# First cross attention: the second spread of the queries issued by ScalarE instead of the SyncE queue

## The diff under test

The helper that issues the six transfers from `QD` to `QP` takes the engine as an argument. The first half is still issued by SyncE at the same place. The second half is no longer issued by SyncE ahead of the load of batch 3; ScalarE issues it, after its wait for the written parts (`qw`, 96) and ahead of the first batch's probabilities. SyncE's own wait for `qw` at 96 goes away. What waits for the spread queries (`ldq1`, VectorE's expansion of batch 2) is the same.

```diff
+    def spread(eng, lo, hi, sem):
+
+        for r, part in enumerate((0, 0, 0, 1, 1, 2)):
+            eng.dma_start(QP[16 * r:16 * r + 16, :, lo:hi], QD[part][:, lo:hi].rearrange("(w i) s -> i w s", i=16)).then_inc(sem, 16)
+
...
-            def spread(lo, hi, sem):
-
-                for r, part in enumerate((0, 0, 0, 1, 1, 2)):
-                    sp.dma_start(QP[16 * r:16 * r + 16, :, lo:hi], QD[part][:, lo:hi].rearrange("(w i) s -> i w s", i=16)).then_inc(sem, 16)
...
             sp.wait_ge(s["qw"], 48)
-            spread(*SPANS[0], s["ldq0"])
+            spread(sp, *SPANS[0], s["ldq0"])
             stack(0, 0, 1)
             pieces(1)
             for g in range(2):
                 spill(1, 1, g)
                 stack(1, 1, g)
-            sp.wait_ge(s["qw"], 96)
-            spread(*SPANS[1], s["ldq1"])
             load(3, 1)
             step(0, 0, True, True)
...
             act.wait_ge(s["qw"], 96)
+            spread(act, *SPANS[1], s["ldq1"])
             probs(0, 0, 0)
```

## The program it belongs to

```python
x = x + _L0_xattn_ref(_layernorm(x), ctx_1024, ctx_1024, mask_BxS2_ik0, Wq, bq, Wk, bk, Wv, bv, Wo, bo)
# x: (32, 64, 128)   ctx_1024: (32, 1601, 128)   16 heads of 8
# inside: q = x Wq + bq, k = ctx Wk + bk, v = ctx Wv + bv,
#         softmax(q k^T / sqrt(8) + mask) v, then Wo and bo
...
```

## Baseline

| what | value |
|---|---|
| median of 3 runs | 3107.29 us (3104.6 to 3109.1) |
| profiled execution: its own time | 3106.74 us |
| profiled execution: span | 3105.0 us |
| mean granted TensorE clock | 0.96 of full speed |
| TensorE matmul busy | 2835.4 us (91%) |
| VectorE / ScalarE / GpSimd busy | 1989.1 / 1480.3 / 1905.7 us |
| DMA over the span | 233.13 MB, mean 75 GB/s |

### Its profile

How to read it: one execution, slowest core, us unless ns; L and a number is a source line. 1 busy time by engine, 2 the same in 40 slices (tenths; PEclk the granted TensorE clock), 3 DMA queues, 4 the chain that set the end, 5 groups by cost and what they waited for, 6 DMA issues and landing times. The chain is left out here.

```text
span 3105.0 us, 67073 instructions
## 1 busy us (share of the span) xinstructions
PE 2835.4 (91%) x22829; PEld 1630.0 (52%) x22829; DVE 1989.1 (64%) x4520; ACT 1480.3 (48%) x2387; POOL 1905.7 (61%) x1278
## 2 busy tenths in 40 slices
PE   5599999999999978998899999999999997887789
PEld 2355555555555566776344444444444443777356
DVE  5477777777777745114566777766777744776653
ACT  3366666666666522333554454444444434223633
POOL 5387878787878721001478888878888872553500
PEclk8799999999999988998999999999999998999789
DMA  6755555555555201001000000000000000000300
GB/s 175 168 185 182 188 180 191 177 194 174 197 173 187 99 3 56 1 0 38 22 22 32 21 23 30 21 22 31 21 27 26 21 1 9 3 3 11 76 4 10
DMA packets 148251, 233.13 MB, mean 75 GB/s; under 512 B 16787, under 2 KB 85851, under 8 KB 148124
## 3 DMA queue, kind: packets, MB, share of 16 engines
q1 hardware_dynamic: 147836, 231.23, 23.3%
q10 hardware_dynamic: 288, 0.13, 0.0%
HBM read 147.80 MB, written 83.52 MB: 74 GB/s over the span
## 5 line engine op out<-in xcount | busy, mean ns | idle before, releaser
L446 POOL TENSOR_TENSOR sb_a_acc<-sb_a_acc,sb_a_PT 128x1024 f32<-128x1024 f32 x252 | 595.8, 2364 | 44.7 <-ACT sb_a_PT L524 38.3
L608 DVE TENSOR_REDUCE sb_a_mx<-ps_a_A 128x1 f32<-128x512 f32 x768 | 506.5, 686 | 106.0 <-PE ps_a_A L772 100.9
L524 ACT ACTIVATE sb_a_PT<-ps_a_SC 128x1024 f32<-128x1024 f32 (+1 forms) x416 | 425.8, 1024 | 296.8 <-PE ps_a_SC L795 271.6
L1693 POOL TENSOR_TENSOR sb_a_acc<-sb_a_acc,sb_a_PT 128x512 f32<-128x512 f32 (+2 forms) x384 | 487.6, 1270 | 37.2 <-ACT sb_a_PT L1789 10.9
L1789 ACT ACTIVATE sb_a_PT<-ps_a_SC 128x1024 f32<-128x1024 f32 (+2 forms) x256 | 234.3, 916 | 563.0 <-PE ps_a_SC L2068 328.2
L1882 DVE TENSOR_REDUCE sb_a_mx<-ps_a_A 128x1 f32<-128x512 f32 x384 | 256.7, 679 | 280.0 <-PE ps_a_A L2043 280.0
L2087 PE MATMUL ps_a_PV<-sb_a_PT,sb_a_XN 128*128 128x512 f32 (+2 forms) x896 | 434.3, 601 | 0.7 <-ACT sb_a_PT L1789 0.7
L2068 PE MATMUL ps_a_SC<-sb_a_QX,sb_a_XT 128*128 128x512 f32 (+1 forms) x832 | 396.7, 596 | 0.0
L772 PE MATMUL ps_a_A<-sb_a_KS,sb_a_QS 97*128 97x512 bf16 x768 | 301.3, 393 | 13.3 <-DVE sb_a_QS L600 7.1
L795 PE MATMUL ps_a_SC<-sb_a_QS,sb_a_KS 105*128 105x128 bf16 (+1 forms) x3328 | 256.8, 220 | 13.5 <-DVE sb_a_QS L622 13.5
L806 PE MATMUL ps_a_PV<-sb_a_PT,sb_a_V 128*32 128x256 f32 (+1 forms) x3328 | 266.3, 392 | 0.4 <-issue 0.3
(11 more groups left out here) (521 smaller groups left out, 5260.6 us busy)
## 6 DMA issues: line engine op xcount, KB each, us to landing
sb_a_C<-in_ctx_dram SPq DMA_DIRECT2D x64, 768.0 KB
a_KD<-sb_a_K SPq DMA_DIRECT2D x192, 256.0 KB, 4.0
sb_a_KS<-a_KD SPq DMA_DIRECT2D x256, 192.0 KB
a_KD<-sb_a_K SPq DMA_DIRECT2D x192, 144.2 KB, 2.7
sb_a_KS<-a_KD SPq DMA_DIRECT2D x256, 108.2 KB
sb_a_QP<-a_QD SPq DMA_DIRECT2D x6, 384.0 KB, 16.7
sb_a_dn<-n_L_ffn_expert_down_dram SPq DMA_DIRECT2D x1, 2048.0 KB, 15.2
a_QD<-sb_a_PT SPq DMA_DIRECT2D x3, 384.0 KB, 5.7
```

Source lines behind the costliest of these rows:

```text
L446: pool.tensor_tensor(acc[:, :], first[:, :], PT[slot(a, j)][:, :], ALU.add).then_inc(s["acc"], 1)
L524: act.activation(PT[slot(a, j)][0:n, :], SC[(a + j) % 2][0:n, :], ACT.Exp).then_inc(s["exp"], 1)
L608: v.tensor_reduce(mx[:, p, c:c + 1], A[u % 2][:, :], AXX, ALU.max).then_inc(s["am"], 1)
L1693: pool.tensor_tensor(acc[a][0:m, :], first, PT[u % 4][0:m, HQ * i:HQ * i + HQ], ALU.add).then_inc(s["acc"], 1)
```

## Expected

The prediction took TensorE's 28.44 us wait for a context load behind the spread as the bound. Of 21.6 us, 5 and 2 came off, about 16 gained: 3107.3 - 16 = 3091 us, 8 times in 10 between 3082 and 3099.

## On the chip

New time over old: 0.9972, so close to no change.

The changed kernel takes 3098.71 us as a median of 7 runs (3095.78 to 3103.51), the kernel before 3107.29 us (3104.6 to 3110.04) beside it: a ratio of 0.9972, 95% interval 0.9963 to 0.9982. It is faster by 8.6 us; the interval says 5.6 to 11.5 us. The mean granted clock is the same, 0.96 of full speed.

What follows compares the result with a forecast made beforehand.

Steps and rivals of the forecast that it cites:

- What bounded the kernel: Ahead of the fourth batch's context: a transfer, not an engine's work, bounds the kernel; TensorE idles 28.44 us until it lands.
- the load waits for the spread's bytes: On SyncE's queue: the context load, issued at 100.84 us, stands behind 2.36 MB of spread, 21.6 us at 109 GB/s.
- The ScalarE cost: ScalarE issues the six transfers near 68 us, where it has nothing to do until after 80 us; the issues take 2.89 us.
- how much of the spread goes into idle DMA time: From 70 to 100 us: most of 17.8 us of DMA idling is filled; about 5 of 21.6 us pushed onto keys.
- slower hand-overs: On the second batch's key chain: write to DRAM, landing and read back each get slower, 2 us more off the gain.
- The sum: At the context load: it lands near 112 us instead of 127.5, the hole shrinks to 10 to 15 us, about 16 gained.
- The slow-down that was named as the way to no gain: On the key chain: the whole 21.6 us plus slower landings; context near 134 us, 3114 us; chances 0.08 within 0.2%, 0.04 slower.

## Afterwards

### Why the prediction was right in its direction and too large in its gain

The main cause: the spread of the last 24 batches' queries fills the DMA engines for about 20 us wherever it stands, because it writes 16 partitions at a time at 117 to 123 GB/s, and what is issued behind it hardly moves until it is through. In the old place that was the load of the fourth batch's context, with TensorE idle; in the new place it is the read-back of the second batch's keys, while TensorE still works on the first batch until 89 us. So part of the time is saved and most of it comes back as a wait for those keys. TensorE's idling falls from 28.4 us ahead of the fourth batch's context to 16.9 + 2.4 us, and the kernel from 3107.3 to 3098.7 us. With the spread left out the kernel took 0.9913 of before (3080.7 us), so it costs 28 us in its old place and still about 18 us in the new; with SyncE issuing it at the new time the kernel took 0.9971 of before against 0.9972 with ScalarE issuing it, so the time, not the queue, is what the change is worth.

Point by point:

- **What bounded the kernel: right.** The prediction put 28.4 us of TensorE's idling down to a context load that stands behind the spread. With the same bytes sent to 96 partitions at once, in the old place, that hole fell to 13.5 us, and with no spread to 4.3 us.
- **That the load waits for the spread's bytes: right.** Once it no longer stood behind them, TensorE could use it 6.6 us after its issue instead of 27.1.
- **The ScalarE cost: right.** Its six issues, estimated near 68 us and seen at 71.3, took 3.3 us in a stretch in which it idled for lack of scores anyway.
- **The term that was mis-sized: how much of the spread goes into idle DMA time.** The DMA engines stood 17.8 us idle by share between 70 and 100 us, and the prediction let the spread fill most of that beside the second batch's key traffic, so that only some 7 us (5 of the spread, 2 of slower hand-overs) would be pushed onto the key chain. It was pushed by far more: the context's load was issued at 114.8 us instead of 100.8 us before the change, and at 96.5 us with the spread left out, which makes some 18 us; TensorE could use it at about 121 us, not 112. The key read-back did not run beside the spread: from 75 to 85 us ScalarE's queue moved 1.23 MB and SyncE's 0.00 MB, with its transfers issued. What filled up was the gap in which SyncE waited for keys to be written (71 to 75 us: 0.29 MB of the spread beside 0.47 MB); the share that looked free during the read-back itself was not to be had.
- **The sum was also rounded up.** By its own terms, 21.6 - 5 - 2, the gain is 14.6 us and the load lands near 113 us; the prediction wrote about 16 us and 112 us.
- **The slow-down that was named as the way to no gain did occur in part.** There the whole spread, plus 6.5 us of slower landings, falls on the chain of write, read back, load, and the time is 3114 us. Most of the spread did fall on that chain. Counted from TensorE's first row maxima to the transposes of the fourth batch's context, the kernel took 65.2 us before, 58.0 us after and 41.3 us with the spread left out: 23.9 us of cost in the old place, 16.7 us in the new. The price left out that 7.2 us are saved by the move. The gap at 71 to 75 us and TensorE's work up to 89 us are where they can be hidden; how they divide isn't shown.
- **A term that was left out:** a second restart at the lower clock. The work between the two holes took 13.0 us after the change (105.97 to 119.01 us) and 10.7 us before (88.86 to 99.51), 2.4 us of the 9.2 us by which the idling shrank; the granted clock was 0.50, the lower of its two levels, from 105 to 110 us, at the start of that work and behind 16.9 us of idling, and 1.00 from 90 to 100 us before. A start 0.4 us later and 0.2 us of idling that went away make up the rest: 28.44 - 16.90 - 2.37 + 0.17 - 2.4 - 0.4 = 6.5 us, and the transposes begin 6.6 us earlier.
- **That the time fell within the range was luck in part.** 3098.7 us lies 0.3 us inside the end of 3082 to 3099 us, and the gain is 8.6 us where 16 was forecast; TensorE's two holes make 19.3 us where one of 10 to 15 us was expected.

The two traces differ by 3.3 us in span and by 6.9 us at the end of the stage. The stages behind it, which the change doesn't touch, took 2022.4 us in the one and 2026.0 us in the other, and 2019 to 2026 us in all six traces. Single executions of the changed kernel differ by more (3095.8 to 3103.5 us, the profiled one being the longest), so this is taken for scatter, though nothing tells its cause.

### What to carry to other kernels

Before a transfer is moved into a stretch with idle DMA share, ask which transfers will stand behind it and who waits for them: here issuing it from a second queue gained nothing over issuing it from the first at the same time, and about 18 of the spread's 28 us stayed, most of it as a wait for what it now held up. Read the rate at full share: a transfer at 117 GB/s where the same kernel reaches 375 (125 to 130 us, the context's load among it) is the thing to mend. At twice the rate the same number of bytes, in the changed kernel's place, cost about 5 us over having no spread instead of 18 (ratios to before of 0.9928 and 0.9972, against 0.9913; the intervals of the first and the last overlap). That run did not put the queries where they are needed, so it shows what a wider write would be worth, not that one can be had.

### What the runs showed of the hardware

- **Two queues, and little sharing for what is issued later.** While ScalarE's transfers ran, what SyncE issued behind them stood still (0.00 MB from 75 to 85 us; 0.11 MB in 8 us with the same bytes sent to 96 partitions at once), though six of its eight issues went through at their usual pace; the last two took 12.0 and 1.9 us. What SyncE had issued before them kept moving: from 73 to 74 us each queue moved 0.14 MB, with 39% and 56% of the engines. The Trainium skill, "DMA: Bandwidth & Descriptors", section "Queues, rings and completion order", has each DMA engine change between its queues after each packet. This case's trace agrees from 73 to 74 us and does not from 75 to 85 us, unless SyncE's transfers had not reached the engines by then. Its section "Issuing engines are not separate DMA queues" says that several issuing engines save only the time to issue; there the runs agree: with SyncE issuing the same transfers at the same time the kernel took 0.9971 of before, with ScalarE 0.9972. Where the second queue was held back, at the engines or before them, wasn't tried and stays open.
- **The rate rose with the partitions written.** The kernel before, from 100 to 122 us, mostly the spread (packets, MB, share of 16 engines):

```profile
q1 hardware_dynamic: 950, 2.58, 106.0%
```

That is 2.58 MB / 22 us = 117 GB/s with every engine counted as busy; to 96 partitions, the same bytes in the same runs of 3 KB but in eight transfers instead of six, it was 241 GB/s in the new place and 278 in the old, also at full share. The Trainium skill, "SBUF — State Buffer", section "Door 1: The DMA port swizzle (why `[64,N]` ≈ `[32,N]`)", gives 16 partitions 4 of 16 ports and about 109 GB/s; the trace is near that, some 10% above.

- **A share below one can be transfers that use few engines.** The key read-back, almost alone in the kernel before from 77 to 82 us, goes at 140 GB/s and 37% of the engines:

```profile
q1 hardware_dynamic: 356, 0.69, 37.1%
```

The Trainium skill, "DMA: Bandwidth & Descriptors", section "Why a DMA increments its semaphore by 16 and not by 1", says that a transfer uses as many engines, up to 16, as divide the slowest dimension of both sides; with 96 rows on one side and 6 pieces on the other that is 6 of 16, or 37.5%, which the trace bears out. Whether another queue's transfers can use the rest during a read-back isn't shown: with the spread issued ahead of it, the read-back itself hardly moved.
